# Weighing attention units two at a time, with four buffers of exps, in a one-core attention and mixture-of-experts kernel

**Trace summary.** The page is one execution under the profiler, slowest core; times in us unless marked ns, Lnnn a source line. Parts: engine busy times, 40 slices in busy tenths (PEclk is TensorE's granted clock), DMA queues, the critical chain, the costliest instruction groups (busy, mean ns, idle before and its releaser), DMA issues.

```text
span 650.4 us, 10902 instructions
## 1 busy us (share of the span) xinstructions
PE 604.7 (93%) x3859; PEld 280.4 (43%) x3859; DVE 475.5 (73%) x1194; ACT 361.2 (56%) x503; POOL 140.7 (22%) x204
## 2 busy tenths in 40 slices
PE   4939968999999989999999999999999999999996
PEld 2702125777777773333333333234323234332343
DVE  7589957666655423888888788887788887876673
ACT  2410142344443447666667666766676766777763
POOL 5337796000000000342342100000010004420110
PEclk9765557999999999999999999999999999999998
DMA  8469510111111124201123001001000001102011
GB/s 242 147 191 312 187 44 13 34 43 37 38 41 34 41 55 136 77 24 57 38 68 105 31 10 37 21 34 57 17 19 3 19 1 33 42 0 57 1 34 32
DMA packets 38333, 39.22 MB, mean 60 GB/s; under 512 B 4314, under 2 KB 31130, under 8 KB 38090
## 3 DMA queue, kind: packets, MB, share of 16 engines
q1 hardware_dynamic: 29498, 27.78, 13.9%
q10 hardware_dynamic: 6736, 6.56, 3.3%
q0 software_dynamic: 2048, 4.20, 2.2%
HBM read 23.58 MB, written 14.84 MB: 59 GB/s over the span
## 4 chain that ended last, share of the span: by engine, by line
PE 80%; DVE 8%; POOL 4%; issue 3%; ACT 3%; DMA 1%; DVEq 0%; ACTq 0%; SPq 0%
PE psO L767 19%; PE psM L727 17%; PE psS L745 16%; PE psO L1154 7%; POOL slot_x L997 4%; PE psS L1111 4%; PE psS L1112 3%; PE psS L1113 3%; PE psM L1141 3%; DVE junk L642 3%; PE psS L748 2%; ACT probs L561 2%; DVE mpart L639 2%; PE psM L682 1%; PE psM L767 1%
## 5 line engine op out<-in xcount | busy, mean ns | idle before, releaser
L561 ACT ACTIVATE probs<-psS 128x1024 f32<-128x1024 f32 (+3 forms) x320 | 269.6, 896 | 121.1 <-PE psS L745 68.6
L639 DVE TENSOR_REDUCE mpart<-psM 128x1 f32<-128x512 f32 x384 | 244.9, 684 | 34.2 <-PE psM L727 32.9
L727 PE MATMUL psM<-K,Q 72*128 72x512 bf16 (+3 forms) x640 | 213.5, 377 | 17.0 <-DVE mpart L642 8.8
L745 PE MATMUL psS<-Q,K 75*128 75x512 bf16 (+3 forms) x640 | 173.2, 348 | 3.1 <-ACT probs L561 2.2
L767 PE MATMUL psO<-probs,VA 128*16 128x512 f32 (+3 forms) x1280 | 141.9, 515 | 0.0
L642 DVE CUSTOM_DVE_ANT_0 junk<-psM,causal 128x128 bf16<-128x128 f32 (+3 forms) x256 | 113.0, 487 | 34.0 <-PE psM L727 32.7
L727 PEld LDWEIGHTS psM<-K,Q 72*128 72x128 bf16 x640 | 56.0, 98 | 178.4 <-DVE mpart L639 82.6
L745 PEld LDWEIGHTS psS<-Q,K 75*128 75x128 bf16 x640 | 60.2, 98 | 59.6 <-ACT probs L561 17.5
L1195 ACT ACTIVATE probs<-psS 128x512 f32<-128x512 f32 x39 | 23.3, 597 | 73.9 <-PE psS L1113 73.9
L451 POOL CAST msplit<-mfull 128x16 bf16<-128x16 f32 x16 | 3.1, 196 | 278.2 <-DVE mfull L648 278.2
L1168 DVE TENSOR_TENSOR ff_xT_low<-psO,ff_xT 128x128 fp32r<-128x128 f32 x39 | 11.4, 291 | 57.8 <-ACT ff_xT L1199 57.8
(11 more groups left out here) (160 smaller groups left out, 518.9 us busy)
## 6 DMA issues: line engine op xcount, KB each, us to landing
K<-kparts SPq DMA_DIRECT2D x16, 288.0 KB
Q<-qparts SPq DMA_DIRECT2D x16, 288.0 KB
attn_raw<-xnT SPq DMA_DIRECT2D x12, 256.0 KB, 2.2
slot_x<-zeros SPq DMA_DIRECT2D x1, 2496.0 KB, 12.2
ff_xg<-slot_x SPq DMA_DIRECT2D x39, 64.0 KB, 1.9
slot_y<-ff_y SPq DMA_DIRECT2D x39, 64.0 KB, 1.5
W<-w1T ACTq DMA_DIRECT2D x1, 2048.0 KB, 17.3
W<-w3T ACTq DMA_DIRECT2D x1, 2048.0 KB, 12.4
```

Source lines behind the costliest of these rows:

```text
L561: nc.scalar.activation(probs[:, q % 2, 2 * p:2 * p + 2, 0:w], psS[:, 2 * p:2 * p + 2, 0:w], ACT.Exp, scale=SCALE).then_inc(s_exp, 1)
L639: nc.vector.tensor_reduce(out=mpart[:, h, i, c:c + 1], in_=bank, axis=AX.X, op=ALU.max).then_inc(m_red, 1)
L727: nc.tensor.matmul(bank[:, 0:w], Q[b][0:SK, i // TC, h, i % TC * P:(i % TC + 1) * P], K[b][0:SK, c, h, 0:w], start=True, stop=True).then_i ...
L745: last = nc.tensor.matmul(psS[:, h, 0:w], K[b][0:SKM, j // TC, h, j % TC * P:(j % TC + 1) * P], Q[b][0:SKM, c, h, first:CW], start=True, s ...
```

**Timings so far.**

| what | us |
|---|---|
| median of 3 runs (lowest, highest) | 651.69 (650.08, 654.86) |
| the profiled execution | 652.15 |
| its span in the trace | 650.4 |
| TensorE matmuls busy | 604.7 (93%) |
| VectorE busy | 475.5 (73%) |
| ScalarE busy | 361.2 (56%) |
| first unit of attention starts in the trace | 242.8 |

**Task.**

```python
xn = layernorm(x)                                  # x: 2048 tokens x 128, f32
Q, K, V = xn @ w_qkv                               # 16 heads of 8
s = softmax(causal(Q @ K.T / sqrt(8))) @ V @ w_o.T
logits = xn @ gate_w.T                             # 8 experts, the best 2 of each token, with weights wte
ffn = sum_e wte[:, e] * ((silu(xn @ w1[e].T) * (xn @ w3[e].T)) @ w2[e].T)
out = x + s * silu(ffn)
```

**Modification.** In every odd unit TensorE weighs two units together, those three and two units back, and none in an even unit. The exps have four buffers in place of two. The two new ones take the room of the token rows X and of the normalised rows xn, and the token rows are fetched anew from memory in the last group. The chunk's rows are evacuated two units after its last unit. The maxima are spread over 87% of the work in units. The mixing of the two experts' rows on GpSimd is cut in four and moved from the last group to the second. In the expert stage the token tile is transposed between the products with w1 and w3, no longer behind both.

```diff
-MAX_END = 0.85
+MAX_END = 0.87
+PB = 4
+def weighed_in(n):
+    if n >= len(ALL_UNITS) - 2:
+        return [n - 2, n - 1] if n == len(ALL_UNITS) - 2 else [n - 1]
+    return [n - 3, n - 2] if n % 2 and n > 2 else []
+PLACED_BEHIND = {(g, NC - 1, TC * p + TC - 1): (g + 1, p) for g in range(NG - 1) for p in range(NC)}
+EVACUATED_IN = {n + 2: (g, c) for n, (g, c, j) in enumerate(ALL_UNITS[:-2]) if j == TC * c + TC - 1}
-SPREAD_AT = {20: [0], 28: [1], 33: [2]}
-PROJECT_AT = {27: [0], 32: [1], 36: [2]}
+SPREAD_AT = {20: [0], 29: [1], 34: [2]}
+PROJECT_AT = {27: [0], 32: [1], 37: [2]}
+MIX_AT = {1: 0, 4: 1, 6: 2, 9: 3}
-        X = sb("X", [P, NT, D])
-        xn = sb("xn", [P, NT, D])
-        probs = sb("probs", [P, 2, HG, CW])
+        probs = sb("probs", [P, PB, HG, CW])
+        X, xn = (probs[:, b, :, :].rearrange("p h (t d) -> p (h t) d", d=D) for b in (2, 3))
+        Xend = Q[0][:, :, :, :].rearrange("p c h n -> p (c h n)").bitcast(F32)[:, 0:NT * D].rearrange("p (i d) -> p i d", d=D)
...
# sync
-                if g == NG - 1 and (c, j) == (0, 2):
+                if g == NG - 1 and (c, j) == (0, 3):
+                    sp.dma_start(Xend, x.rearrange("(i p) d -> p i d", p=P)).then_inc(x_back, 16)
...
# gpsimd
-                if c == NC - 1 and j % TC == TC - 1 and g < NG - 1:
-                    pool.wait_ge(o_mm, n + 1)
-                    place_v(g + 1, j // TC)
-                if g == NG - 1 and (c, j) == (0, 0):
-                    fin.pool_mix(pool, route)
-                    fin.pool_gate_den(pool)
+                if n >= 3 and ALL_UNITS[n - 3] in PLACED_BEHIND:
+                    pool.wait_ge(o_mm, n - 2)
+                    place_v(*PLACED_BEHIND[ALL_UNITS[n - 3]])
+                if g == 1 and c == NC - 1 and j in MIX_AT:
+                    fin.pool_mix(pool, route, MIX_AT[j])
+                if g == NG - 1 and n % NU - 1 in GATE_AT:
+                    fin.pool_gate_den(pool, GATE_AT[n % NU - 1])
...
# scalar
-                if n == len(ALL_UNITS) - 1:
-                    evacuate(g, NC - 1, 0, CW // 2, psM[:, 1, :])
-                    if p == 0 and n >= 2:
-                        act.wait_ge(o_mm, n - 1)
-                    nc.scalar.activation(probs[:, q % 2, 2 * p:2 * p + 2, 0:w], psS[:, 2 * p:2 * p + 2, 0:w],
+                    if p == 0 and n >= PB:
+                        act.wait_ge(o_mm, n - PB + 1)
+                    nc.scalar.activation(probs[:, q % PB, 2 * p:2 * p + 2, 0:w], psS[:, 2 * p:2 * p + 2, 0:w],
                                          ACT.Exp, scale=SCALE).then_inc(s_exp, 1)
-                if j == 0 and n:
-                    evacuate(*((g, c - 1) if c else (g - 1, NC - 1)))
+                if n in EVACUATED_IN:
+                    evacuate(*EVACUATED_IN[n])
+                if n == len(ALL_UNITS) - 2:
+                    evacuate(g, NC - 1, 0, CW // 2, psM[:, 1, :])
...
# tensor
-                    if q:
-                        weigh(g, q - 1, last and q > UNIT_AT[(NC - 1, 0)])
-                    elif g:
-                        weigh(g - 1, NU - 1)
+                    for n in weighed_in(g * NU + q):
+                        weigh_unit(n)
...
# experts, tensor
-            for w, done in ((0, self.u1_mm), (1, self.u3_mm)):
-                self.three_passes(psS[:, 2 * b + w, :], self.xT_high[:, b, :], self.xT_low[:, b, :], w, first
-                                  ).then_inc(done, 1)
+            self.three_passes(psS[:, 2 * b, :], self.xT_high[:, b, :], self.xT_low[:, b, :], 0, first
+                              ).then_inc(self.u1_mm, 1)
         if self.live(s, 0):
...
             nc.tensor.transpose(self.turned(psO), self.xg[:, s % 3, :], ident[:, :]).then_inc(self.t_mm, 1)
+        if self.live(s, 1):
+            self.three_passes(psS[:, 2 * b + 1, :], self.xT_high[:, b, :], self.xT_low[:, b, :], 1, first
+                              ).then_inc(self.u3_mm, 1)
```

More of the change, by code:

```diff
@@ L231, in build @@
         VA = sb("VA", [P, NT, HG, VW])
-        probs = sb("probs", [P, 2, HG, CW])
+        probs = sb("probs", [P, PB, HG, CW])
         junk = sb("junk", [P, 3, CW], BF16)
+        X, xn = (probs[:, b, :, :].rearrange("p h (t d) -> p (h t) d", d=D) for b in (2, 3))
+        Xend = Q[0][:, :, :, :].rearrange("p c h n -> p (c h n)").bitcast(F32)[:, 0:NT * D].rearrange("p (i d) -> p i d", d=D)
         QP = W2[:, :].bitcast(BF16)[:, 0:NC * NPART * CW].rearrange("p (c a n) -> p c a n", c=NC, a=NPART)
-        KP = probs[:, :, :, :].rearrange("p b h n -> p (b h n)").bitcast(BF16)[:, 0:NC * NPART * CW].rearrange(
+        KP = probs[:, 0:2, :, :].rearrange("p b h n -> p (b h n)").bitcast(BF16)[:, 0:NC * NPART * CW].rearrange(
             "p (c a n) -> p c a n", c=NC, a=NPART)
@@ L243, in build @@
         orow = xnT[:, :].rearrange("p (c n) -> p c n", c=NC)
+        x_back = sem("x_back")
         x_in = [sem(f"x_in{k}") for k in range(NC)]
@@ L288, in build @@
         halves = [a[:, :, :, :].rearrange("p c h n -> p (c h n)").bitcast(F32) for a in (Q[1], K[1])]
-        ffn = Ffn(nc, sb, sem, probs[:, :, :, :].rearrange("p b h n -> p (b h) n"), route, (W1, W3, W2), halves)
+        ffn = Ffn(nc, sb, sem, probs[:, 0:2, :, :].rearrange("p b h n -> p (b h) n"), route, (W1, W3, W2), halves)
         fin = Final(nc, sem, W1, W3, W2, Vp, orow, wo_sb, wo_last, take_den, rest)
@@ L380, in _ @@
                         turned(*ITEMS[k][1:])
-                if j == 1 and (c or g):
+                if j == 2 and (c or g):
                     before = (g, c - 1) if c else (g - 1, NC - 1)
@@ L661, in _ @@
                 max_item(n)
-            fin.dve(dve, link, psM, psS, X)
+            fin.dve(dve, link, psM, psS, Xend, x_back)
         @block.tensor
@@ L767, in weigh, with weigh_unit @@
                         last = nc.tensor.matmul(bank[32 * h:32 * h + VW, lo:hi], VA[:, j, h, :],
-                                                probs[:, q % 2, h, lo - first:hi - first],
+                                                probs[:, q % PB, h, lo - first:hi - first],
                                                 start=(j == 0), stop=(j == TC * c + hi // P - 1))
                 last.then_inc(o_mm, 1)
+            def weigh_unit(n):
+                g, q = divmod(n, NU)
+                weigh(g, q, g == NG - 1 and q >= UNIT_AT[(NC - 1, 0)])
             def attention(g, last=False):
@@ L794, in attention @@
                     fin.spread(pe, 3, psM, o_row)
-                    weigh(g, NU - 1, last)
+                    weigh_unit(g * NU + NU - 1)
             pe.wait_ge(v_ok, NC)
@@ L1289, in act, with pool_gate_den @@
         if k == 0:
-            act.wait_ge(self.mix_ok, 1)
+            act.wait_ge(self.mix_ok, NC)
         self.nc.scalar.activation(self.rows[0][:, self.chunk(k), :], self.gate[:, self.chunk(k), :], ACT.Exp,
                                   scale=-1.0).then_inc(self.gate_exp, 1)
[L1294 to L1298, removed]
+    def pool_gate_den(self, pool, k):
+        e = self.rows[0][:, self.chunk(k), :]
+        pool.wait_ge(self.gate_exp, k + 1)
+        self.nc.gpsimd.tensor_scalar(e, e, 1.0, None, ALU.add).then_inc(self.gate_den, 1)
     def pool_gate(self, pool):
@@ L1304, in pool_gate, with pool_mix, dve @@
             self.nc.gpsimd.tensor_tensor(y, y, self.rows[0][:, self.chunk(k), :], ALU.mult).then_inc(self.gate_ok, 1)
-    def pool_mix(self, pool, route):
+    def pool_mix(self, pool, route, k):
         nc = self.nc
-        pool.wait_ge(self.rows_in, 16 * 2 * NT)
+        if k == 0:
+            pool.wait_ge(self.rows_in, 16 * 2 * NT)
+        i = self.chunk(k)
         for b, w in enumerate((route.w1, route.w2)):
[L1311 to L1316, removed]
+            nc.gpsimd.tensor_tensor(self.rows[b][:, i, :], self.rows[b][:, i, :],
+                                    w[:, i].unsqueeze(2).to_broadcast([P, TC, D]), ALU.mult).then_inc(self.weighted, 1)
+        pool.wait_ge(self.weighted, 2 * k + 2)
+        nc.gpsimd.tensor_tensor(self.gate[:, i, :], self.rows[0][:, i, :], self.rows[1][:, i, :],
+                                ALU.add).then_inc(self.mix_ok, 1)
+    def dve(self, dve, link, psM, psS, X, x_back):
         nc = self.nc
@@ L1331, in residual @@
             dve.wait_ge(self.gate_ok, c + 1)
+            dve.wait_ge(x_back, 16)
             dve.wait_ge(self.proj_mm, k + 1)
```

**Predicted.** The prediction took TensorE to bound attention while maxima are formed; 651.7 us less 15.4 for saved switches plus 3.5 of new waits gave about 640 us, between 632 and 648 eight times in ten.

**Effect.** New time over old: 1.0236, so slower.

The kernel took 665.81 us (663.2 to 673.09) against 652.51 us before: a ratio of 1.0236, 95% interval 1.0189 to 1.0283. It became 2.4% slower. The profiled execution took 664.44 us.

A forecast was written before the change was run, and what follows sets the result against it.

The forecast's parts named there:

- 0.23 us a pair: Weighings in attention: entering costs 0.13 us, leaving 0.10; a pair saves about 0.23, over 67 pairs 15.4 us.
- 3 to 4 us of new waits: Attention, where reductions bunch: three banks at 0.686 us a reduction nearly bridge a pair's 1.85 us; 3 to 4 us lost.
- VectorE's spare 8 us of 50: Attention while maxima are formed: VectorE idles some 8 us of 50 anyway, which was to soften the pairs' gaps.
- The strongest way to the other side: Attention: VectorE starves, banks stay full, each of 67 pairs costs TensorE 0.34 us for its 0.23 gain, ending at 659 us.
- next to nothing: Last eighth of the units: ScalarE keeps pace with TensorE, so next to nothing is counted as saved there.
- zero, give or take 2 us: Expert stage: the earlier transpose of the token tile removes no work from TensorE, so zero, give or take 2 us.
- The prediction had -12: Whole kernel: the change in time from summing 651.7 - 15.4 + 3.5 to about 640 us.

**Why the prediction was wrong.**

The main cause of the slowdown is the pairing itself. The changed kernel took 665.81 us, 2.4% more than before; with one weighing per unit and all the rest of the change kept it took 652.13 us, 0.1% under the kernel before, with an interval that holds no change. With the maxima spread over 85% as well it took 646.27 us, 0.8% faster than before. With the pairs kept and the maxima over 85% it took 665.09 us, so at 85% the pairs cost 18.8 us. The late end of the maxima is a second cause, but it is worth something only without the pairs: 5.9 us with single weighings, 0.7 us with pairs. The rest of the change is a gain, through the expert stage.

1. That a pair saves one switch into and out of the weighing was right, and so was its size. The forecast was 0.23 us a pair. From unit 8 to unit 136 the weighings, with their switches, went from 121.8 to 107.5 us, which is 0.22 us for each of 64 pairs. The Trainium skill, TensorEngine Tiling (Array Packing), section Key Properties, says that changing the tiling mode drains TensorE. The 0.22 us fit that, as a pair makes one such change into the column strips and one back in place of two each; no run here shows the drain itself.

2. The step that failed was "3 to 4 us of new waits". It came from the count that, while a pair holds TensorE for 1.85 us, VectorE lives on the three banks of score blocks, at 0.686 us a reduction. The gaps between the other matmuls grew by 24.0 us in the same units (11.8 to 35.8), or 0.375 us a pair against the 0.22 it saves; 12.3 us of them stand ahead of the blocks for the maxima. With single weighings and the rest of the change kept the gaps were 11.5 us. The count needs three full banks at the start of each pair (3 x 0.686 = 2.06 us), allows TensorE little wait for filling them, and looks at VectorE alone. In the changed kernel's trace, around 415 us, TensorE waits three times for a bank between two pairs. VectorE still idled 47.6 us inside the 64 pairs, 0.74 us of the 1.58 us that a pair lasts on average. Narrow blocks are not the main reason: behind three blocks of full width it was 0.65 us. VectorE's spare 8 us of 50 did not make up for this, as part of its idle time falls where there is no block to reduce.

3. ScalarE was left out of that count. The scores have four banks, which one unit fills, so four buffers of exps let no exp be taken ahead of the scores. The gaps ahead of scores grew from 3.4 to 14.5 us. The Trainium skill, PSUM — Partial Sum Buffer, section Specifications (TRN2), gives a partition eight banks of 512 f32 values. The kernel's three PSUM tensors take four, three and one of these banks, so none was left for a deeper queue.

4. The strongest way to the other side that the prediction named was this: VectorE is starved, and TensorE then waits half a reduction, 0.34 us, for each pair. The 0.375 us measured come close, but partly by luck: only 0.19 us a pair stand ahead of the blocks that VectorE reduces, and 0.17 us ahead of the scores, which that account left out. With reductions over half the columns the gaps fell only from 35.8 to 30.7 us; how they split between VectorE and ScalarE stays open. The 659 us given for it left out what follows.

5. For the last eighth of the units the prediction counted next to nothing, since ScalarE keeps pace there. Units 136 to 159 took 68.3 us in place of 55.7. Two things did that. The maxima over 87% in place of 85% had no term in the sum. They end 8 us later, the last group's unit 24 waits 2.8 us for them, and the granted clock is then 0.51 for 5 us and 0.81 for the next 5; with single weighings the difference between 87% and 85% was 8.0 us in these units, with pairs 3.7 us. And the pairs also cost where no maxima are formed: units 147 to 159 took 33.8 us with pairs and 30.7 us with single weighings, both with maxima over 85%.

6. The transpose of the token tile was put at zero, give or take 2 us, because it removes no work. With the transpose put back behind both products the first exps came 8.4 us later. In the step compared the expert stage repeats after 3.39 us in place of 3.56, and its eight products with w2 hold the chain for 0.89 us in place of 1.09; from the first to the last such products it is 121.4 us in place of 129.7. What exactly those products waited for was not tried.

The start of attention, -8.4 us, units 0 to 136, +8.3, units 136 to 159, +12.6, and -0.2 behind them make the 12.3 us between the spans. The prediction had -12.

**What to carry to other kernels.**

Before two pieces of work on the busiest engine are put together, ask what the other engines live on meanwhile: not their mean load counts, but the work that is queued for them when the burst begins, and the room to queue it. A buffer behind a consumer (the exps) does not deepen the queue in front of it (the banks of scores). And a constant moved along with a change, as the 85% here, deserves its own term: find who waits last for the work that it delays.

**What was not expected of the hardware.**

TensorE's clock fell to half in the last group of the changed kernel and of all six variants, while the kernel before kept 1.00 from 580 to 630 us. In the changed kernel TensorE was busy 1.63 of 5 us, and the granted clock was 0.51 in the next 5 us, the lower of its two levels (1.2 GHz). With maxima over 85% and pairs it was busy 3.84 of 6 us, and then had 0.50 over 6 us. The kernel before had a stretch with 3.64 of 5 us busy (585 to 590 us) and kept 1.00 in it and behind it. With single weighings and maxima over 85% TensorE was busy 3.25 of 4 us (594 to 598 us) and had 0.50 in the next 2 us. So how the fall hangs on the activity before stays open. A wait near the end can cost more than its own length: with single weighings at 87% TensorE waited 3.8 us for the last maxima, and units 136 to 159 took 8.0 us longer than at 85%.
